# Two layers of graph attention and adjacency products on 8 cores: a new order of SyncE's transfers around a batch's last pair, and a new place for the last pair turned through DRAM

## What was changed

SyncE's two routines that turn a tensor through DRAM are each cut into the writes ("aside") and the read ("back"). In a step it now issues the pair's writes, then the store of a finished batch, then the writes of h's blocks, and only then the pair's read and h's read. Before, the store came first, then the pair's writes and read, then h's writes and read. In step 28, for pair 27 (the last one through DRAM), ScalarE makes pT_hi ahead of the high parts of queries and keys, and VectorE makes pT_lo ahead of their low parts; the split of the output of pair 26 (oT_hi, oT_lo) also moves, on GpSimd ahead of h2_lo. In step 29 TensorE turns pair 28 behind the scores and the first half of the query and key products, where it did so before both.

```diff
--- before.py
+++ after.py
@@ -342,19 +342,21 @@
                 sp.wait_ge(drained["w1"], b * NT + NT)
                 sp.dma_start(out[b].rearrange("(t p) d -> p t d", p=P), xr[:, b % RING, :, :]).then_inc(x_stored[b % RING], 16)
 
-            def turn_blocks(n):
+            def blocks_aside(n):
 
                 sp.wait_ge(h_blocks_ready, (n - FIRST_BY_BLOCKS + 1) * NT)
                 for a in range(QUADS):
                     sp.dma_start(h_aside[:, :, a, :].rearrange("q r x -> r q x"),
                                  h_blocks[a * QUAD:(a + 1) * QUAD, :, :, :, :].rearrange("p q k t j -> p q (k t j)")).then_inc(h_aside_ready, 16)
+
+            def blocks_back(n):
+
                 sp.wait_ge(h_aside_ready, (n - FIRST_BY_BLOCKS + 1) * QUADS * 16)
                 sp.dma_start(h_turned.rearrange("p a k t j -> p (a k t j)"), h_aside.rearrange("q r a x -> (q r) (a x)")).then_inc(h_turned_ready, 16)
 
-            def turn_probabilities(g):
+            def probabilities_aside(g):
 
                 k = dma_index(g)
-                aside = prob_aside[k % 2]
                 if k == 0:
                     for piece in (2, 3):
                         sp.wait_ge(w_lo["w1"][piece], 1)
@@ -362,13 +364,18 @@
                     sp.wait_ge(prob_turned_ready, (k - 1) * 16)
                 sp.wait_ge(prob_blocks_ready, (k + 1) * 2)
                 for a in range(QUADS):
-                    sp.dma_start(aside[:, :, a, :].rearrange("q r x -> r q x"),
+                    sp.dma_start(prob_aside[k % 2, :, :, a, :].rearrange("q r x -> r q x"),
                                  prob_blocks[a * QUAD:(a + 1) * QUAD, :, :, :, :].rearrange("p q e c j -> p q (e c j)")).then_inc(prob_aside_ready, 16)
+
+            def probabilities_back(g):
+
+                k = dma_index(g)
                 sp.wait_ge(prob_aside_ready, (k + 1) * QUADS * 16)
                 if 1 <= k and g < LAST_BY_DMA:
                     sp.wait_ge(pT_hi_done, g * 2)
                     sp.wait_ge(pT_ready, g * 2)
-                sp.dma_start(turned_home(g).rearrange("p a e c j -> p (a e c j)"), aside.rearrange("q r a x -> (q r) (a x)")).then_inc(prob_turned_ready, 16)
+                sp.dma_start(turned_home(g).rearrange("p a e c j -> p (a e c j)"),
+                             prob_aside[k % 2].rearrange("q r a x -> (q r) (a x)")).then_inc(prob_turned_ready, 16)
 
             load_w_after("wo", "wq")
             load_w_after("w1", "wk")
@@ -380,12 +387,17 @@
                     sp.wait_ge(mask_ready, 1)
                     sp.wait_ge(filled["adj"], 2)
                     load_x(RING - 1)
+                by_blocks = c == 3 and FIRST_BY_BLOCKS <= i + 2 < NB
+                if by_dma(g):
+                    probabilities_aside(g)
                 if c == 0 and i >= 3:
                     store_out(i - 3)
+                if by_blocks:
+                    blocks_aside(i + 2)
                 if by_dma(g):
-                    turn_probabilities(g)
-                if c == 3 and FIRST_BY_BLOCKS <= i + 2 < NB:
-                    turn_blocks(i + 2)
+                    probabilities_back(g)
+                if by_blocks:
+                    blocks_back(i + 2)
                 if c == 0 and i >= 3 and i - 3 + RING < NB:
                     sp.wait_ge(x_stored[(i - 3) % RING], ((i - 3) // RING) * 16 + 16)
                     load_x(i - 3 + RING)
@@ -486,6 +498,8 @@
                     pool.tensor_tensor(prob[:, e, :, :, :], prob[:, e, :, :, :],
                                        rtotal[:, e * NT:(e + 1) * NT].unsqueeze(1).unsqueeze(3).to_broadcast((P, NT, NT, P)),
                                        ALU.mult).then_inc(prob_ready, 1)
+                if g == LAST_BY_DMA + 1:
+                    oT_lo(LAST_BY_DMA - 1)
                 if c == 0 and i >= 3:
                     h2_lo(i - 2)
                 if c == 1 and i == 2:
@@ -515,8 +529,6 @@
                     scales(mv2, mv2_ready, ve2, var2_ready, rs2, rs2_ready, i - 1, range(NT))
                     if g < LAST:
                         shifts(mv2, rs2, rs2_ready, nm2, nm2_ready, i - 1, range(NT))
-                if g == LAST_BY_DMA + 1:
-                    oT_lo(LAST_BY_DMA - 1)
 
             oT_lo(LAST - 1)
 
@@ -670,8 +682,13 @@
                     hi_of_both("adj", 0)
                 if g == LAST - 1:
                     hi_of_both("y", NB - 3)
+                if g == LAST_BY_DMA + 1:
+                    for e in range(2):
+                        pT_hi_of_turned(LAST_BY_DMA, e)
                 if g + 2 <= LAST and not short(g):
                     hi_of_both("qk", g + 2)
+                if g == LAST_BY_DMA + 1:
+                    oT_hi(LAST_BY_DMA - 1)
                 if g == 2 * PAIRS:
 
                     for t in range(NT):
@@ -686,10 +703,6 @@
                     weight_hi("wo", g - 1)
                 if g in W1_HI_STEPS:
                     weight_hi("w1", W1_HI_STEPS.index(g))
-                if g == LAST_BY_DMA + 1:
-                    oT_hi(LAST_BY_DMA - 1)
-                    for e in range(2):
-                        pT_hi_of_turned(LAST_BY_DMA, e)
                 if c == 3 and FIRST_BY_BLOCKS <= i + 2 < NB:
                     n = i + 2
                     act.wait_ge(nm1_ready, (n - FIRST_BY_BLOCKS + 2) * NT)
@@ -914,11 +927,11 @@
                     drain_both("adj", 0)
                 if g == LAST - 1:
                     drain_both("y", NB - 3)
-                if 1 <= g and g + 2 <= LAST and not short(g):
-                    drain_both("qk", g + 2)
                 if g == LAST_BY_DMA + 1:
                     for e in range(2):
                         pT_lo_of_turned(LAST_BY_DMA, e)
+                if 1 <= g and g + 2 <= LAST and not short(g):
+                    drain_both("qk", g + 2)
                 if c == 3 and FIRST_BY_BLOCKS <= i + 2 < NB:
                     n = i + 2
                     if n > FIRST_BY_BLOCKS:
@@ -1231,10 +1244,13 @@
 
             for g in range(1, LAST - 1):
                 i, c = divmod(g, PAIRS)
-                if not by_dma(g - 1):
+                behind = g == LAST_BY_DMA + 2
+                if not by_dma(g - 1) and not behind:
                     turn(g - 1)
                 scores(g)
                 qk_phase(g + 2, 0, ALL_K)
+                if behind:
+                    turn(g - 1)
                 if c == 2 and short(g - 1):
                     rows_phase("wo", i - 1, 0, ALL_K[:3])
                     qk_phase(g + 2, 1, ALL_K[:2])
```

## The computation

```python
# x: (64, 256, 512), adj: (256, 256), weights 512 x 512, H = 8 heads of 64, fp32
h = maximum(layernorm(x), 0)
q, k, v = h @ Wq + bq, h @ Wk + bk, h @ Wv + bv            # per head
scores = einsum("bqhd,bkhd->bhqk", q, k) / sqrt(64) + (1 - adj) * -1e9
x = x + einsum("bhqk,bkhd->bqhd", softmax(scores), v).reshape(b, n, d) @ Wo + bo
h = maximum(layernorm(x), 0)
x = x + einsum("nm,bmd->bnd", adj, h) @ W1 + b1
```

## The kernel as it stood

| | before |
|---|---|
| time, median of 3 runs | 354.5 us (352.5 to 355.54) |
| profiled execution: its own time | 352.63 us |
| profiled execution: span of the slowest core | 350.5 us |
| spans of the 8 cores | 344.7 to 350.5 us |
| busy: TensorE matmul, VectorE, ScalarE, GpSimd | 331.5, 258.0, 225.8, 211.0 us |
| mean granted TensorE clock, cores 0 to 7 | 0.980 to 0.995 |
| DMA moved | 37.12 MB, mean 106 GB/s |

### One profiled run, no edit

One profiled execution on the slowest core, in us unless ns is written; L12 is line 12 of the kernel. 1 busy time (PEld: TensorE's weight loads), 2 busy tenths in 40 slices (PEclk: granted clock), 3 DMA queues, 4 the chain that ended last, 5 costly groups with the idle time before them and its releaser, 6 DMA issues.

```text
span 350.5 us, 10622 instructions; the slowest of 8 cores (344.7 to 350.5 us)
## 1 busy us (share of the span) xinstructions
PE 331.5 (95%) x4239; PEld 312.1 (89%) x4239; DVE 258.0 (74%) x706; ACT 225.8 (64%) x591; POOL 211.0 (60%) x241
## 2 busy tenths in 40 slices
PE   8989999999999998999989997999989994999996
PEld 8979998999999997889979997999978993999885
DVE  4787878788689867897598957888677764568673
ACT  2588877777976675667755577458756564565430
POOL 2174865756499454984848846687548844565331
PEclk9999999999999999999989999899999997899999
DMA  6939400000001376444654456542753430000103
GB/s 177 286 113 232 159 2 2 2 3 4 2 2 32 96 241 199 131 120 123 181 182 122 123 161 191 191 122 75 250 160 120 122 122 0 2 2 3 62 0 120
DMA packets 26072, 37.12 MB, mean 106 GB/s; under 512 B 2332, under 2 KB 17704, under 8 KB 26024
## 3 DMA queue, kind: packets, MB, share of 16 engines
q1 hardware_dynamic: 25864, 35.93, 33.6%
q0 software_dynamic: 160, 0.52, 0.9%
HBM read 21.24 MB, written 15.20 MB: 104 GB/s over the span
## 4 chain that ended last, share of the span: by engine, by line
PE 52%; DVE 15%; DMA 12%; SPq 8%; ACT 5%; issue 4%; POOL 2%; DVEq 0%; ACTq 0%; POOLq 0%
PE dense L1063 20%; PE dense L1007 15%; PE probT L1170 7%; DMA prob_aside<-stage 6%; PE score L1149 4%; DMA h_aside<-h_blocks 4%; SPq L365 4%; DMA xr<-L_gnn_Wv 3%; DVE logit L859 2%; PE dense L1316 2%; SPq L349 1%; PE probT L1131 1%; DVE xr L783 1%; DVE pT_lo L799 1%; DVE hT_lo L772 1%
## 5 line engine op out<-in xcount | busy, mean ns | idle before, releaser
L486 POOL TENSOR_TENSOR prob<-prob,rtotal 128x512 f32<-128x512 f32 x64 | 65.6, 1041 | 40.8 <-DVE rtotal L791 40.7
L655 ACT ACTIVATE prob<-logit,low 128x256 f32<-128x256 f32 x128 | 63.9, 502 | 20.1 <-DVE low L859 19.5
L1007 PE MATMUL dense<-hT_hi,wq_hi 64*128 64x256 f32 x208 | 59.6, 287 | 7.2 <-DVE qk L760 6.9
L1007 PE MATMUL dense<-hT_hi,wk_hi 64*128 64x256 f32 x208 | 59.7, 287 | 0.0
L1007 PE MATMUL dense<-hT_lo,wk_hi 64*128 64x256 f32 x208 | 59.0, 283 | 0.0
L1007 PE MATMUL dense<-hT_hi,wk_lo 64*128 64x256 f32 x208 | 58.9, 283 | 0.0
L1007 PE MATMUL dense<-hT_lo,wq_hi 64*128 64x256 f32 x208 | 58.9, 283 | 0.0
L1007 PE MATMUL dense<-hT_hi,wq_lo 64*128 64x256 f32 x208 | 58.9, 283 | 0.0
L859 DVE CUSTOM_DVE_ANT_0 logit<-score,mask 128x256 f32<-128x256 f32 x128 | 47.4, 418 | 8.0 <-PE score L1149 7.9
L592 ACT ACTIVATE orest<-probT 64x256 f32<-64x256 f32 x64 | 24.3, 380 | 39.9 <-PE probT L1170 39.0
L445 POOL TENSOR_TENSOR oT_lo<-omain,oT_hi 128x256 fp32r<-128x256 f32 x32 | 24.1, 754 | 40.3 <-ACT oT_hi L596 40.3
(11 more groups left out here) (205 smaller groups left out, 1167.8 us busy)
## 6 DMA issues: line engine op xcount, KB each, us to landing
prob_aside<-stage SPq DMA_DIRECT2D x68, 128.0 KB, 2.4
stage<-prob_aside SPq DMA_DIRECT2D x17, 512.0 KB, 3.6
xr<-x SPq DMA_DIRECT2D x7, 512.0 KB, 5.5
out<-xr SPq DMA_DIRECT2D x7, 512.0 KB, 5.1
h_aside<-h_blocks SPq DMA_DIRECT2D x16, 128.0 KB, 3.6
h<-h_aside SPq DMA_DIRECT2D x4, 512.0 KB, 4.0
stage<-L_gnn_Wq SPq DMA_DIRECT2D x4, 256.0 KB, 5.5
stage<-L_gnn_Wk SPq DMA_DIRECT2D x4, 256.0 KB, 6.0
```

The lines of the kernel that those rows point to most:

```text
L486: pool.tensor_tensor(prob[:, e, :, :, :], prob[:, e, :, :, :], rtotal[:, e * NT:(e + 1) * NT].unsqueeze(1).unsqueeze(3).to_broadcast((P, N ...
L655: act.activation(prob[:, e, :, t, :], logit[:, e, t, :].rearrange("p (m n) -> p m n", m=NT), ACT.Exp, bias=low[:, k:k + 1], scale=-1.0, ac ...
L1007: mm = pe.matmul(accs[part][:, 0:N], (wq, wk)[part][s][own, k, cols(c)], hT_of(n // PAIRS)[m][own, k, :], start=(phase == 0 and k == 0 and ...
```

## Timing with the edit

The edit saved 4.3% of the run time.

| | before | after |
|---|---|---|
| time, median | 355.02 us (352.5 to 355.62) | 339.23 us (338.57 to 340.37) |
| ratio, 95% interval | | 0.9572, 0.9515 to 0.9628 |
| span of the slowest core in the profile | 350.5 us | 336.5 us |
| spans of the 8 cores | 344.7 to 350.5 us | 335.4 to 336.5 us |
| mean granted clock, 8 cores | 0.980 to 0.995 | 0.999 to 1.000 |

The kernel became 15.8 us faster, where 9 were forecast. The eight cores, 5.8 us apart before, now end within 1.1 us of each other.

A forecast was written before the change was run, and what follows sets the result against it. The prediction took TensorE to bound the kernel, busy 331.5 of 350.5 us. Batch waits 6, late stage net 2.8 and clock 1 summed to 9.8 us, cut to 9 for new waits: 345.5 us, range 341 to 350.5.

The forecast's parts named there:

- The clock term: Late stretch at granted clock 0.79: about 3 of 14 us lost; 1 us counted back, nothing at the batches.
- Waits at the batches: TensorE's four waits before a new batch's query and key products, 6.9 us in all: 6 us would go.
- The last pair's split: Late stage, pair 27: split moved ahead of the qk work shrinks the 3.5 us wait by about 2.3.
- The late turn: Turning pair 28 later hides the 1.6 us wait for omain; 1.1 us charged for less work before its attention.
- The discount: New waits, at the store beside a read and attention after the late turn, cut 9.8 us to 9.
- The way to the other side: Crowded writes delay the pair's read some 2 us per batch, late turn saves nothing: 359 us; over 1% slower, chance 0.04.

## Afterwards

### Why the prediction missed

The forecast was 345.5 us, 9 us less; measured were 15.8 us less, 339.23 us, below the forecast's range of 341 to 350.5. The direction and the places were right, and the waits nearly so. The step that failed is the term for TensorE's clock: "I count 1 us back here and nothing at the batches". In the traces it measured 4.6 us.

- **Main cause.** The change removes stretches in which TensorE stood idle for VectorE, 6.9 us in four waits at the batches and 5.1 us in two waits near the end, and with them the falls of its clock to 1.2 GHz that came behind such waits. In the two traces 8.6 us are waits and 4.6 us clock. With the waits left as they were but filled with 86 matmuls whose results are overwritten, the kernel before went from 352.96 to 347.76 us (an interval of 3.8 to 7.8 us), and the clock, 0.980 to 0.995 over the cores of the traced kernel before, was 0.999 to 1.000. So the clock is worth about 5.2 us there, and not 1. With the late steps of the change alone (the order of the transfers as before) the kernel took 346.14 us, and the clock from 280 to 300 us was 1.00 on all cores.
- **The clock term.** On the slowest core of before, each of two batches lost 1.1 us to it, and the late stretch 2.4 us (0.6 us in the first half of the attention of the last pair through DRAM, the other 1.8 up to the score of pair 30, a stretch of 12.45 us before, against 10.62 in the kernel after with pair 28 turned early as before, which keeps its clock there): 4.6 us in all. The rows that showed it had been at hand: the clock of 0.79 in 14 us, from which the forecast itself read 3 us, and 24 products in 2.56 us where the same 24 take 1.42. Of the 3 us it read the forecast kept a third, and of the slow products nothing, though no row gave a reason.
- **One core was read for eight.** The time is that of the slowest core, and the falls differ: from 280 to 300 us the clock was 0.74 to 0.91 over the cores, and the spans went from 344.7 to 350.5 us. Whichever core had lost most set the time. In twelve further executions of the kernel before, cores with a mean clock of 0.995 took 346.5 us on average, those at 0.98 took 349.2, and the two at 0.966 took 353.9 and 354.4; in eight of the twelve the slowest core was at 0.976 or less, below the 0.981 of the traced one. In the trace of the kernel after all end between 335.4 and 336.5 us.
- **Waits at the batches.** Forecast 6 of 6.9 us. TensorE's wait there fell by 5.2 us, to 1.7, and 0.9 us came back as a longer wait for GpSimd's low part of the probabilities. Net 4.4 us by the chain: 1.1 at each batch. The mechanism was right: VectorE's stop of 2.24 us for the write of the pair before is gone. With SyncE's new order alone, the late steps as before, the kernel took 347.33 us, with those waits at 1.6 us. Once they are gone, GpSimd's and ScalarE's work at the start of a batch is next.
- **The last pair's split.** Forecast: the wait of 3.5 us shrinks by 2.3. It went entirely. Before, the split ran beside GpSimd's h_lo and took 2.71 us; moved earlier it runs alone and took 1.29 us. The forecast names no such gain, and the 1.2 us of wait that it left standing are near these 1.4 us.
- **The late turn.** Forecast 1.6 us less 1.1 of a new wait, 0.5 net. With the turn put back early and all else kept, the chain is 0.74 us longer. This step was near.
- **The discount.** 0.8 us were taken off for new waits, at the store beside a read and at the attention after the late turn. A new wait of 0.9 us did come, but for GpSimd's low part at the batches, and the 4.4 us above are net of it. The waits sum to 4.4 + 3.5 + 0.7 = 8.6 us, against 6 + 2.8 = 8.8 before the discount and 8.0 with it: that this came out close is in part luck, as too much at the batches made up for too little at the last pair.
- **What is left.** The remaining 0.9 us of the 14 in the two traces were there before the first changed line, and are a difference between cores and executions. The medians differ by 15.8 us, 1.8 more than the spans of the traces; the lower clocks of the slowest core in most of the twelve executions fit that, but they were not traced.
- **The way to the other side**, that the crowded writes delay the pair's read by some 2 us in all four batches and all other gains go, did not happen: the pair's read was issued at 159.21 us, at 161.06 before, about as much sooner as the products around it (1.92 us), and from 110 to 290 us no engine waited for a read of a pair in either trace. Its price of 359 us was also not the sum of its terms: four delays of 2 us on 354.5 give 362.5; 359 would need some 3.5 us of gains to be left.

The Trainium skill's page "TensorE: Matmul & The Clock Gate" (the section Terms) puts the penalty of throttled time at that time times the share of pulses held back, a half at the lower level. By that rule a clock of 0.79 over 14 us is an estimate of 2.9 us if TensorE is busy throughout; the trace's 2.4 us agrees, as TensorE was busy for 8.9 of the 14 us.

### What to carry to other kernels

A wait of the busiest engine is to be priced as the wait plus what the granted clock shows behind it: compare the same group of matmuls there and elsewhere, on all cores, and keep that loss in the sum in full. When a change moves an operation, take its duration from where it will run, not from where it ran beside another engine. In one queue of transfers, put what is ready and has a long way ahead of what must still wait.

### What the runs showed of the hardware

- TensorE's clock falls after it has waited, and late. In 289 to 293 us of the kernel before it was busy 0.78 of 4 us and the clock still 1.00; in the 8 us behind, with work to do, it was 0.57:

```profile
289.00:293.00 4.00, 0.78 (x8) 1.00 0.00 0
293.00:301.00 8.00, 6.12 (x62) 0.57 0.01 2
```

- Batch waits of equal length gave a fall on some cores and not on others: the four waits of the kernel before sum to 6.9 us on cores 0 and 7, and from 180 to 230 us the clock was 0.95 on core 0 and 1.00 on core 7. A single idle stretch of 1.6 us near 287 us, with the turn early, gave none on any core.
- VectorE with two inputs from SBUF and GpSimd slow each other: the two pieces of pT_lo took 2.71 us beside GpSimd and 1.29 alone, GpSimd's oT_lo 1.17 us against 0.74. The Trainium skill's page "SBUF — State Buffer" (Who interferes with whom) says that such a VectorE instruction contends with a GpSimd instruction that reads SBUF. The trace agrees, and shows them taking turns. These are the two pieces of each, in the kernel before (shortest, median, longest in ns; first and last start in us):

```profile
L461 POOL TENSOR_TENSOR h_lo<-stage,h_hi x2: 1270/1492/1713, 289.7 to 290.9; 128x512 fp32r<-128x512 f32 x2
L799 DVE TENSOR_TENSOR pT_lo<-stage,pT_hi x2: 1039/1392/1745, 290.5 to 291.4; 128x512 fp32r<-128x512 f32 x2
```

The first piece on GpSimd, which started first, was not slowed (1.27 us; without VectorE beside it two pieces took 2.56 us). Each piece behind it started while the other engine was at work and ended about 0.6 us (VectorE, which takes 0.69 us alone) or 1.1 us (GpSimd) after the other engine's piece had ended. So a piece waited for the rest of the other engine's piece, and not for its whole length.
